# Last image's states of other kinds, a longer ring of C tiles, and a new order of the steps

## The diff under test

The last image's kinds become ACCPAPCCAPAACACC, so that states 2 and 12 go from P to C, state 8 from P to A and state 15 from A to C: six A, four C and six P become six A, seven C and three P. The ring of C tiles has eight places, where it had four, so a load of C waits for the product eight states back. The lists of steps of all engines but VectorE's repeated steps are put in another order, and `finish` is written anew for the new kinds. The diff is cut: left out are the other parts of the lists, of the same sort.

```diff
-H_RING, C_RING, IN_RING, B_RING, D_RING, X2_RING, A_RING = 8, 4, 4, 4, 4, 3, 2
+H_RING, C_RING, IN_RING, B_RING, D_RING, X2_RING, A_RING = 8, 8, 4, 4, 4, 3, 2
...
 KIND = "ACCPACCACPACPACC"
-LAST_KIND = "ACPPAPCCPPAAPACA"
+LAST_KIND = "ACCPAPCCAPAACACC"
 ODD_KIND = "ACCPACCACPACPACC"
 FIRST_KIND = "DD" + KIND[2:]
 KINDS = [FIRST_KIND] + [ODD_KIND if b % 2 else KIND for b in range(1, IMAGES - 1)] + [LAST_KIND]
...
         @block.sync
...
             def steps(b, done, coming, later):
...
                 load_b(b, 9)
                 load_b(b, 10)
                 load_c(b, 6)
+                load_c(b, 7)
+                load_c(b, 8)
                 load_b(b, 11)
                 load_b(b, 12)
-                load_c(b, 7)
-                load_c(b, 8)
                 load_c(b, 9)
                 load_b(b, 13)
+                load_b(b, 14)
                 load_c(b, 10)
-                load_b(b, 14)
-                if later:
-                    load_x(later)
+                load_b(b, 15)
                 load_c(b, 11)
-                load_b(b, 15)
                 load_c(b, 12)
                 if coming:
                     store_bc(coming)
                 load_c(b, 13)
                 load_c(b, 14)
+                if coming:
+                    load_b(coming, 1)
                 load_c(b, 15)
                 if coming:
                     load_b(coming, 0)
-                    load_b(coming, 1)
+                    load_c(coming, 0)
                     load_b(coming, 2)
                     load_b(coming, 3)
                     load_b(coming, 4)
-                    load_c(coming, 0)
                     load_b(coming, 5)
                     load_c(coming, 1)
                     load_b(coming, 6)
...
         @block.tensor
...
             def finish(j):
                 done = j + -1
+                hid_residual(done)
                 sum_state(done, 13)
                 sum_state(done, 14)
                 sum_state(done, 15)
-                hid_residual(done)
+                hid_proj(done)
+                turn_input(j, 1)
+                turn_input(j, 2)
+                turn_input(j, 3)
+                turn_input(j, 4)
                 sum_state(j, 0)
-                hid_proj(done)
-                turn_input(j, 4)
                 skip(j, 0)
                 sum_state(j, 1)
+                skip(j, 1)
                 hid_mean(done)
                 sum_state(j, 2)
                 sum_state(j, 3)
                 sum_state(j, 4)
+                turn_input(j, 8)
+                turn_input(j, 9)
+                sum_state(j, 5)
+                turn_input(j, 5)
+                turn_input(j, 6)
+                sum_state(j, 6)
+                turn_input(j, 7)
+                turn_input(j, 10)
                 out_mean(done)
-                out_square(done)
-                sum_state(j, 5)
-                sum_state(j, 6)
-                turn_input(j, 10)
-                skip(j, 1)
                 turn_input(j, 11)
                 sum_state(j, 7)
+                sum_state(j, 8)
+                turn_input(j, 12)
+                out_square(done)
+                sum_state(j, 9)
+                turn_input(j, 13)
                 out_final(done)
-                sum_state(j, 8)
-                turn_input(j, 13)
-                sum_state(j, 9)
                 sum_state(j, 10)
-                hid_residual(j)
-                turn_input(j, 15)
                 sum_state(j, 11)
                 sum_state(j, 12)
                 sum_state(j, 13)
                 sum_state(j, 14)
                 sum_state(j, 15)
+                hid_residual(j)
+                turn_input(j, 14)
+                turn_input(j, 15)
                 hid_proj(j)
                 warm(2)
                 hid_mean(j)
...
             def steps(b, done, coming, later):
...
                     conv(coming, 1)
                 sum_state(b, 2)
                 turn_input(b, 5)
+                turn_input(b, 7)
                 if coming:
                     gate_proj(coming)
-                turn_input(b, 7)
                 sum_state(b, 3)
                 turn_input(b, 6)
+                sum_state(b, 4)
                 if coming:
                     step_proj(coming, 1)
-                sum_state(b, 4)
+                skip(b, 0)
                 if coming:
                     step_proj(coming, 0)
-                skip(b, 0)
                 sum_state(b, 5)
                 turn_input(b, 8)
+                turn_input(b, 10)
                 if coming:
                     bc_proj(coming)
-                turn_input(b, 10)
-                if coming:
-                    bt_turn(coming)
                 sum_state(b, 6)
                 turn_input(b, 9)
+                if coming:
+                    bt_turn(coming)
                 sum_state(b, 7)
-                if coming:
-                    dut_turn(coming, 0)
                 if later:
                     qkv(later)
+                if coming:
+                    dut_turn(coming, 0)
                 sum_state(b, 8)
                 turn_input(b, 11)
+                if later:
+                    scores(later)
+                turn_input(b, 13)
                 if coming:
                     dut_turn(coming, 1)
-                turn_input(b, 13)
+                skip(b, 1)
                 sum_state(b, 9)
                 turn_input(b, 12)
-                sum_state(b, 10)
                 if done:
                     out_square(done)
-                if later:
-                    scores(later)
+                sum_state(b, 10)
                 sum_state(b, 11)
                 turn_input(b, 14)
+                if coming:
+                    turn_input(coming, 0)
+                if later:
+                    attn_turn(later)
                 sum_state(b, 12)
                 turn_input(b, 15)
-                if coming:
-                    turn_input(coming, 0)
+                if later:
+                    attn_out(later)
                 if done:
                     out_final(done)
-                if later:
-                    attn_turn(later)
-                skip(b, 1)
-                if later:
-                    attn_out(later)
             program(pe, prologue, steps, finish)
...
         @block.scalar
...
             def steps(b, done, coming, later):
                 ps_decay(b, 0)
                 ps_decay(b, 1)
-                if coming:
-                    residual(coming)
+                sb_decay(b, 4)
+                act_input(b, 5)
+                sb_decay(b, 5)
                 ps_decay(b, 2)
                 sb_decay(b, 1)
                 sb_decay(b, 2)
                 sb_decay(b, 3)
-                sb_decay(b, 4)
-                act_input(b, 5)
-                sb_decay(b, 5)
+                if coming:
+                    residual(coming)
+                sb_decay(b, 7)
                 act_input(b, 7)
                 if coming:
                     rms_inverse(coming)
-                sb_decay(b, 7)
                 if done:
                     hid_squares(done)
                 ps_decay(b, 3)
...
         @block.gpsimd
...
             def finish(j):
+                product(j, 1)
                 product(j, 2)
                 product(j, 3)
                 product(j, 4)
                 product(j, 5)
                 scan_input(j, 8)
                 scan_input(j, 9)
+                scan_input(j, 10)
+                scan_input(j, 11)
                 scan_input(j, 12)
+                product(j, 6)
+                product(j, 7)
+                scan_input(j, 13)
+                scan_input(j, 14)
+                product(j, 12)
                 product(j, 8)
                 product(j, 9)
                 product(j, 10)
                 product(j, 11)
-                scan_input(j, 14)
-                product(j, 12)
+                scan_input(j, 15)
                 product(j, 13)
+                product(j, 14)
                 product(j, 15)
...
         @block.vector
...
             def finish(j):
                 done = j + -1
                 scan(j, 1)
+                product(j, 0)
+                scan(j, 2)
                 product(j, 1)
                 gated(done)
-                scan(j, 2)
+                product(j, 2)
+                product(j, 3)
+                product(j, 4)
+                product(j, 5)
                 scan(j, 3)
                 scan(j, 4)
                 scan(j, 5)
                 scan(j, 6)
+                scan(j, 7)
+                product(j, 6)
+                product(j, 7)
                 hid_norm(done)
-                product(j, 6)
-                scan(j, 7)
-                product(j, 7)
                 scan(j, 8)
                 scan(j, 9)
-                out_norm(done)
+                product(j, 8)
+                product(j, 9)
+                product(j, 10)
                 scan(j, 10)
                 scan(j, 11)
```

(122 more changed lines are left out.)

## What the kernel has to compute

```python
def mamba_mixer(x, W_in, conv_w, conv_b, W_x, W_dt, b_dt, A_log, Dp, W_out):
    ...
    hs = _silu(conv(hs) + conv_b)                # I = 128 channels, 256 places, 4 directions
    dt_r, Bm, Cm = jnp.split(hs @ W_x.T, [R, R + N], axis=-1)     # N = 16 states
    dt = jax.nn.softplus(dt_r @ W_dt.T + b_dt)
    A = -jnp.exp(A_log)
    def step(state, inp):
        dt_t, B_t, C_t, u_t = inp
        dA = jnp.exp(dt_t[:, :, None] * A)
        state = dA * state + dt_t[:, :, None] * B_t[:, None, :] * u_t[:, :, None]
        y = jnp.einsum('bin,bn->bi', state, C_t)
        return (state, y)
    ...
    y = ys.transpose(1, 0, 2) + hs * Dp
    y = y * _silu(gate)
    return y @ W_out.T
```

## Baseline

| | before |
|---|---|
| time, median of 3 runs | 825.79 us (824.23 to 826.94) |
| time of the profiled execution | 824.67 us |
| span of the profile | 822.7 us |
| TensorE (PE) busy | 794.9 us, 97% of the span |
| VectorE (DVE) busy | 768.6 us, 93% |
| ScalarE (ACT) busy | 754.6 us, 92% |
| GpSimd (POOL) busy | 752.4 us, 91% |
| DMA engines, mean busy share (load queue) | 84.3% |

### Profiler output for the unedited kernel

One profiled execution on the slowest core, in us unless ns is written; L12 is line 12 of the kernel. 1 busy time (PEld: TensorE's weight loads), 2 busy tenths in 40 slices (PEclk: granted clock), 3 DMA queues, 4 the chain that ended last, 5 costly groups with the idle time before them and its releaser, 6 DMA issues.

```text
span 822.7 us, 10871 instructions
## 1 busy us (share of the span) xinstructions
PE 794.9 (97%) x2882; PEld 415.8 (51%) x2882; DVE 768.6 (93%) x522; ACT 754.6 (92%) x1534; POOL 752.4 (91%) x347
## 2 busy tenths in 40 slices
PE   7699999999999999999999999999999999999896
PEld 5255455454555545555555555555555555555353
DVE  3599999999999999999999999999999999999892
ACT  5999999999999999999999999999999999998751
POOL 0699999999999999999999998999999999999992
PEclk9899999999999999999999999999999999999999
DMA  1789879898898989889898998989889898988860
GB/s 48 291 265 317 296 244 318 297 328 292 284 317 257 320 291 325 293 277 328 245 331 300 293 319 256 324 281 328 282 293 319 277 326 270 316 288 304 287 211 3
DMA packets 71116, 231.20 MB, mean 281 GB/s; under 512 B 12560, under 2 KB 15888, under 8 KB 71056
## 3 DMA queue, kind: packets, MB, share of 16 engines
q1 hardware_dynamic: 71056, 230.52, 84.3%
HBM read 227.34 MB, written 3.15 MB: 280 GB/s over the span
## 4 chain that ended last, share of the span: by engine, by line
PE 77%; ACT 10%; DMA 4%; POOL 3%; issue 3%; DVE 3%; SPq 0%; DVEq 0%; POOLq 0%; ACTq 0%
PE ps_y L629 42%; PE ps_x L604 8%; PE ps_w L509 6%; PE ps_w L522 3%; ACT scaled L932 3%; PE ps_y L619 3%; ACT ps_x L894 2%; DMA b_all<-bc_dram 2%; PE ps_w L548 2%; POOL inp L1160 2%; PE ps_w L561 2%; PE ps_w L556 1%; POOL state L1171 1%; PE ps_w L540 1%; PE ps_w L486 1%
## 5 line engine op out<-in xcount | busy, mean ns | idle before, releaser
L629 PE MATMUL ps_y<-state,packed 128*128 128x512 f32 x1024 | 473.8, 598 | 3.2 <-POOL state L1171 3.1
L1160 POOL TENSOR_TENSOR inp<-du,b_all 128x1024 f32<-128x1024 f32 x174 | 406.6, 2367 | 37.6 <-DMA b_all<-bc_dram 33.7
L1171 POOL TENSOR_TENSOR state<-state,c_all 128x1024 f32<-128x1024 f32 x133 | 311.9, 2363 | 2.1 <-DVE state L1345 1.6
L1352 DVE TENSOR_TENSOR_SCAN ps_x<-ps_x,inp 128x1024 f32<-128x1024 f32 x123 | 279.2, 2280 | 10.8 <-ACT ps_x L894 8.2
L629 PEld LDWEIGHTS ps_y<-state,packed 128*128 128x128 f32 x1024 | 187.7, 191 | 199.9 <-issue 188.8
L894 ACT ACTIVATE ps_x<-step,a_neg 128x1024 f32<-128x1024 f32 x174 | 192.2, 1110 | 11.1 <-DVE state L1361 6.1
L932 ACT ACTIVATE scaled<-dut,bt 128x128 f32<-128x128 f32 x640 | 195.0, 392 | 1.5 <-PE ps_x L604 1.5
L1345 DVE TENSOR_TENSOR_SCAN state<-decay,ps_x 128x1024 f32<-128x1024 f32 x82 | 185.9, 2268 | 0.5 <-PE ps_x L604 0.4
L1361 DVE TENSOR_TENSOR state<-ps_x,c_all 128x1024 f32<-128x1024 f32 x123 | 149.6, 1216 | 2.3 <-DMA c_all<-bc_dram 0.5
L1352 DVE TENSOR_TENSOR_SCAN state<-ps_x,inp 128x1024 f32<-128x1024 f32 x51 | 116.1, 2279 | 2.2 <-ACT ps_x L894 0.6
L907 ACT ACTIVATE decay<-step,a_neg 128x1024 f32<-128x1024 f32 x82 | 93.4, 1140 | 0.2 <-DVE step L1327 0.2
(11 more groups left out here) (130 smaller groups left out, 639.5 us busy)
## 6 DMA issues: line engine op xcount, KB each, us to landing
c_all<-bc_dram SPq DMA_DIRECT2D x256, 512.0 KB, 6.0
b_all<-bc_dram SPq DMA_DIRECT2D x174, 512.0 KB, 7.7
bc_dram<-bc_rows SPq DMA_DIRECT2D x64, 32.0 KB, 4.6
xa<-in_x_t SPq DMA_DIRECT2D x16, 64.0 KB, 5.7
out<-ofin SPq DMA_DIRECT2D x16, 64.0 KB, 4.9
packed<-in_packed SPq DMA_DIRECT2D x1, 635.0 KB, 4.1
packed<-in_packed SPq DMA_DIRECT2D x1, 129.0 KB, 2.1
w_qkv<-in_w_qkv SPq DMA_DIRECT2D x1, 64.0 KB, 2.2
```

Source lines behind the costliest of these rows:

```text
L629: last = mm(ps_y[:, HALF * half:HALF * (half + 1)], ident, state[n % H_RING][:, HALF * half:HALF * (half + 1)], start=(n == 0), stop=(n == ...
L1160: tt(inp[i % IN_RING][:, :], du[b.buf][:, :], b_all[i % B_RING][:, :], ALU.mult).then_inc(pool_inputs, 1)
L1171: tt(state[n % H_RING][:, :], state[n % H_RING][:, :], c_all[n % C_RING][:, :], ALU.mult).then_inc(pool_products, 1)
L1352: v.tensor_tensor_scan(held if KINDS[b.num][n] == "P" else x, x, inp[i % IN_RING][:, :], 0.0, ALU.mult, ALU.add).then_inc(scans, 1)
```

## Measured

The kernel needs nearly the same time, 0.24% less.

The kernel takes 823.55 us, median of 20 runs (821.78 to 825.41), where before it took 825.75 us in 20 runs (824.23 to 830.55). The ratio is 0.9976 with a 95% interval of 0.9966 to 0.9985, or 2.0 us less (1.2 to 2.8 us).

What follows compares the result with a forecast made beforehand. The prediction took all four engines as full in the middle, and GpSimd, then VectorE, as the limit in the last image. Repeated steps at 0, 2.5 plus 1 us off 825.8 gave 822.3 us, range 817 to 827.

Steps and rivals of the forecast that it cites:

- GpSimd ends last in the last image: Last image, 760 to 790 us: GpSimd busy 29.83 of 30 us, VectorE with 3.5 us free, TensorE 4.7.
- VectorE becomes the limit once it takes three products: Last image: VectorE gains three products, 3.65 us, and becomes the limit, so only about 2.5 of GpSimd's 7.1 us are kept.
- these 3.5 us: Last image: total gain forecast, 2.5 plus 1 us, off 825.8 us.
- 2.5 us for products that end earlier: Last image: GpSimd loses three products, 7.1 us, of which about 2.5 us are kept.
- 1 us for the sums behind them: End of last image: last state's product 1.2 us shorter on VectorE, one 1.8 us sum may move ahead; 1 us counted.
- the repeated steps would come out at 0, give or take 3 us over the run: Long middle of the run: all four engines full, so reordering the repeated steps brings little, 0 give or take 3 us.
- The way to a slower kernel that was named ahead: Repeated steps: ScalarE's and TensorE's new order adds a 0.5 us wait in 15 images, 7.5 us, giving 830 us; slower 0.15.
- the longer ring of C tiles brings little: Middle of the run: C tiles, counted together with the reordered repeated steps, bring little, 0 give or take 3 us.
- the larger chance (0.57): Whole kernel: chance 0.57 of faster, against 0.28 the same and 0.15 slower.

## Review

### Why the prediction was right, and where its terms were off

The main cause of the measured outcome: the new division and order of the last image's work saves 3 to 4.5 us, and the new order of the repeated steps gives back about half of it. With the last image's part alone (and the old order of the repeated steps) the kernel took 821.83 us, 0.9955 of before; with the new order of the repeated steps alone it took 827.17 us, 1.0019. By these ratios the two add to 3.7 less 1.6, 2.1 us saved, and the whole change measured 0.9976, 2.0 us. The intervals (2.6 to 4.9 us saved, 0.4 to 2.7 us lost) are wide enough that so close an agreement is partly chance; the profiles carry it better, with 48.75 for 48.51 us an image, and at the end 58.40 for 62.91 us, or 59.4 to 59.8 us in executions in which TensorE's clock fell.

*That GpSimd ends last in the last image, and that VectorE becomes the limit once it takes three products.* The first is right: before, GpSimd's last product ended at 806.45 us and VectorE's at 805.12 us. The second is right but not the whole of it. With the last image's part alone and the short C ring, VectorE was busy 46.69 of the 46.76 us from image 13's last norm to its last product, so it could not have ended earlier; yet the chain of waits there still ends with a product of GpSimd and the three sums behind it, and VectorE's last product falls due just as its own sum is to begin. The two tie. The last stretch, from image 13's last norm to image 15's, went from 62.91 to 58.40 us: 4.5 us, where 3.5 had been forecast.

*The terms of these 3.5 us.* The forecast counted 2.5 us for products that end earlier and 1 us for the sums behind them. Read at VectorE's last product, the first was about right and the second too small: that product ended at 802.98 us, and before at 805.12 (start 803.92, 1.20 us), 2.1 us earlier; and the gating that waits for the sums began 2.1 us after that product (805.06) and not 4.5 us (809.62), 2.4 us less. The reason is GpSimd, which the forecast did not follow further once VectorE was to be the limit: freed of the products of states 2, 12 and 15, it finished the one that the last three sums queue behind 4.6 us earlier (799.53 for 804.12 us), so that these sums, 5.4 us in both, ran under VectorE's last work and not behind it. Whether the kinds alone or the new order of the last image's lists makes this was not tested: no run has one without the other. That GpSimd's last product ended 6.9 us earlier, close to the 7.1 us of the three products, speaks for the kinds.

*That the repeated steps would come out at 0, give or take 3 us over the run, because TensorE's work there and VectorE's list do not change and all four engines are full.* This is the term that was mis-sized, though inside its margin. An unchanged amount of work does not mean an unchanged pace: the same instructions took 48.51 us an image before and 48.75 us after, 3.0 us over 13 images. With the new order of the repeated steps alone the first image ends 1.0 us earlier (124.78 for 125.77 us), so that 2 of the 3 us remain in the profile. The way to a slower kernel that was named ahead, one new wait of 0.5 us in each image, 7.5 us in all, was right in that every image grew longer, and two and a half times too large; which wait it is, the runs did not show.

*That the longer ring of C tiles brings little.* Right. With it and without it the pace is 48.51 us, and with the last image's part the times are 821.83 and 821.17 us, intervals overlapping. With the ring of eight GpSimd's waits for B tiles are gone (8.2 us between 120 and 756 us before, none in the whole change), but it then waits for VectorE's scans instead (1.1 us before, 10.7 us in the whole change), and the pace is no better for it.

*The time.* 823.55 us against a forecast of 822.3 us, in the range, and faster, as the larger chance (0.57) had it, though by 0.24% only. That it came so near is partly luck: the end of the kernel gained about 1 us more than forecast in the execution without a fall of the clock, the repeated steps lost 2 us that had been put at nothing, and the two errors work against each other.

What stays open: which part of the new order costs the 0.24 us. In the whole change the chain of waits leaves TensorE at the edge of each image for ScalarE's scaling and decay and VectorE's two scans, which it did not before. But putting that edge back alone made 49.01 us an image, the residual alone put back 49.17 us, and ScalarE's whole list put back 52.02 us (870.73 us in all). Of what was tried, the order of before is better only as a whole; which pairs of moves belong together was not tried, and neither were TensorE's, GpSimd's and the load queue's lists put back alone.

### What to carry to other kernels

When four in-order engines are each over 95% busy, as here in the middle of the run, price a new order of steps by the pace of one image, read from an instruction that comes once per image; 0.24 us an image cost 3 us here, two thirds of what the end of the kernel gained. Test the part that acts once and the part that repeats as two kernels before keeping both: here the first alone was better than the two together. At the end of a kernel, look at which product the last sums queue behind, and what can run under them, before counting busy time.

### What the runs showed of the hardware

TensorE's clock fell in the last image of some executions and not of others. Windows of after (us; PE, PEld, DVE, ACT and POOL busy, then granted clock, DMA share, GB/s):
```profile
...
766.00:768.00 2.00, 1.57 (x4) 0.38 (x2) 2.00 (x2) 0.00 (x0) 2.00 (x2) 1.00 1.00 367
768.00:770.00 2.00, 0.92 (x8) 0.40 (x8) 2.00 (x4) 1.47 (x3) 2.00 (x2) 1.00 1.03 416
770.00:772.00 2.00, 1.43 (x10) 1.13 (x7) 2.00 (x2) 2.00 (x8) 2.00 (x2) 0.78 1.00 410
772.00:774.00 2.00, 2.00 (x6) 1.12 (x5) 2.00 (x2) 2.00 (x3) 2.00 (x2) 0.50 1.05 309
...
```
In the run with the last image's part and the short ring:
```profile
...
764.00:766.00 2.00, 0.25 (x1) 0.00 (x0) 2.00 (x4) 0.48 (x1) 2.00 (x2) 1.00 0.54 205
766.00:768.00 2.00, 1.35 (x9) 0.53 (x10) 2.00 (x4) 2.00 (x6) 2.00 (x2) 1.00 0.88 303
...
```
TensorE's timeline where the clock was low, in after:
```profile
...
770.90 1.75 PE L609 MATMUL ps_x<-packed,scaled 128*128 128x128 f32 x8 [0.57 <-DVE state L1408]
772.45 2.92 PE L634 MATMUL ps_y<-state,packed 128*128 128x512 f32 x4
...
```
The same work in the other run:
```profile
...
767.90 1.06 PE L608 MATMUL ps_x<-packed,scaled 128*128 128x128 f32 x8 [0.57 <-DVE state L1406]
768.80 1.88 PE L633 MATMUL ps_y<-state,packed 128*128 128x512 f32 x4
...
```
In both TensorE stood idle a few microseconds earlier while it waited for VectorE's gating of image 14, 1.5 us in after and 1.8 us in the other run. In after the granted clock then went to 0.50, 1.2 GHz, and was at 1.00, 2.4 GHz, again from 775 us on; in the other run it stayed at 1.00 there. At the low clock eight transposes and the four records of a sum took 1.75 and 2.92 us, at the full clock 1.06 and 1.88 us, and in after the chain of waits ran through them.

Of the six profiled kernels with the new last image, the clock fell there in three, and their last images took 59.43, 59.83 and 59.84 us; it did not in three others, which took 58.40 us each. A fall goes with 1.0 to 1.4 us there. It is not always so dear: with the old last image and the new repeated steps the clock also fell to 0.50, between 776 and 782 us, and the last image took 63.01 us where before, without a fall, took 62.91; there the chain of waits ran through a load and GpSimd's inputs at that time, and not through TensorE. The times of the whole change point the same way, if loosely: of its 20 runs the seven with a mean granted clock of 0.991 or 0.992, the profiled one among them, took 824.39 to 824.76 us, the nine with 0.993 or 0.994 822.99 to 823.55 us; but two with 0.989 took 823.38 and 823.57 us.

The Trainium skill, TensorE: Matmul & The Clock Gate, Part 1 on the HAM clock gate, says that the default state of that clock is the throttled one and activity releases it. The trace agrees in the two levels and in the idle time ahead of the fall, and shows besides that as long an idle time need not end in a fall: this wait of TensorE was 1.5, 1.8 and 1.8 us where the clock fell and 1.5, 1.8 and 1.9 us where it did not.
